# The first channel mix of a turn goes ahead of the slot numbers of the pair before, on VectorE

## The edit

In each turn VectorE's program had the label and slot work of the pair scattered in that turn first, and the first channel mix behind it. Now the mix, with the two waits that stand ahead of it, comes first. No instruction is added or taken away.

```diff
                         placing = O and not (isinstance(o, int) and o == 0)
-                        if placing:
-                            label(o - 1)
-                            pick_slots(o - 1)
                         if K:
                             after(dve, mix_pool, "diff", k)
                             after(dve, mix_pe, "r", k - 1)
                             mix("v", k)
+                        if placing:
+                            label(o - 1)
+                            pick_slots(o - 1)
                         if O:
                             add_attention(o)
```

## The computation

```python
def reference(x, ...):
    h = _L0_tok_ref(x, ...)                    # frames, DFT, mel, log, DCT, projection to 192
    h = h + _L0_attn_ref(_layernorm(h), ...)
    h = h + _L0_ffn_ref(_layernorm(h), ...)
    return h

def _L0_attn_ref(x, ...):
    xx = jnp.pad(x, ((0, 0), (1, 0), (0, 0)))[:, :-1, :]
    xk = x * time_mix_k + xx * (1.0 - time_mix_k)      # and xv, xr in the same way
    k, v, r = xk @ Wk.T, xv @ Wv.T, xr @ Wr.T
    y = _wkv(time_decay, time_first, k, v)             # a scan over the 500 frames
    return (jax.nn.sigmoid(r) * y) @ Wo.T

def _L0_ffn_ref(x, ...):
    h = jax.nn.relu(x @ Wr1.T + br1)
    score = h @ Wr2.T + br2
    _, idx = jax.lax.top_k(score, 2)
    w = softmax over the two chosen experts
    for e in range(8):
        out = out + w[..., e] * (relu(x @ W1[e].T + b1[e]) @ W2[e].T + b2[e])
```

## Where the time went without the edit

| | us |
|---|---|
| median of 3 executions (1176.97 to 1183.44) | 1177.68 |
| the profiled execution | 1176.97 |
| its span | 1175.1 |

### One profiled run, no edit

How to read it: one execution, slowest core, us unless ns; L and a number is a source line. 1 busy time by engine, 2 the same in 40 slices (tenths; PEclk the granted TensorE clock), 3 DMA queues, 4 the chain that set the end, 5 groups by cost and what they waited for, 6 DMA issues and landing times.

```text
span 1175.1 us, 19402 instructions
## 1 busy us (share of the span) xinstructions
PE 970.6 (83%) x5532; PEld 803.0 (68%) x5532; DVE 861.2 (73%) x1838; ACT 618.0 (53%) x967; POOL 454.5 (39%) x350
## 2 busy tenths in 40 slices
PE   3876987979888887535504999999999999999996
PEld 1434564645455453515304999999999999999996
DVE  2387987878789795846162878777778787778775
ACT  2355563546363534320223666666666666666664
POOL 0000007162524435252472444444444443444444
PEclk9988978887887878666656999999999999999998
DMA  3000103030201111413135766777767676767750
GB/s 105 16 14 1 41 0 91 4 86 9 70 25 49 46 29 52 126 55 98 50 108 173 166 161 163 168 168 167 173 168 167 159 163 170 170 165 171 171 156 2
DMA packets 119682, 119.74 MB, mean 102 GB/s; under 512 B 47175, under 2 KB 98579, under 8 KB 119455
## 3 DMA queue, kind: packets, MB, share of 16 engines
q1 hardware_dynamic: 87135, 93.55, 27.9%
q0 software_dynamic: 32448, 25.01, 12.7%
HBM read 85.52 MB, written 34.31 MB: 102 GB/s over the span
## 4 chain that ended last, share of the span: by engine, by line
PE 55%; DVE 13%; issue 12%; POOL 10%; ACT 6%; DMA 3%; SPq 1%; POOLq 0%; DVEq 0%; ACTq 0%
PE ps L625 22%; PE ps L636 13%; POOL slots L826 9%; PE ps L643 8%; PE ps L466 3%; DMA slots<-rows_s,posu 3%; DVE wkv_cols L920 2%; PE ps L603 1%; PE ps L604 1%; DVE wkv_cols L927 1%; PE ps L499 1%; PE ps L575 1%; PE ps L576 1%; DVE late_cols L958 1%; PE ps L500 1%
## 5 line engine op out<-in xcount | busy, mean ns | idle before, releaser
L860 POOL DMA_INDIRECT out_rows<-yb,ids x140 | 230.7, 1648 | 294.5 <-DMA out_rows<-yb,ids 227.0
L826 POOL DMA_INDIRECT slots<-rows_s,posu x128 | 184.7, 1443 | 181.1 <-issue 181.1
L625 PE MATMUL ps<-x_hi,w_ahl 128*128 128x256 f32 x1260 | 224.7, 287 | 1.7 <-DVE x_lo L1175 1.6
L466 PE MATMUL ps<-mixed_cols,late_cols 128*128 128x500 f32 x336 | 164.6, 647 | 27.4 <-DVE mixed_cols L912 26.2
L625 PEld LDWEIGHTS ps<-x_hi,w_ahl 128*128 128x128 f32 x1260 | 180.4, 191 | 3.9 <-ACT x_hi L774 2.0
L636 PE MATMUL ps<-w_s,midt_hi 128*128 x840 | 165.0, 345 | 0.0
L466 PEld LDWEIGHTS ps<-mixed_cols,late_cols 128*128 128x128 f32 x336 | 69.8, 214 | 113.5 <-issue 94.1
L636 PEld LDWEIGHTS ps<-w_s,midt_hi 128*128 128x128 f32 x840 | 144.2, 188 | 0.0
L794 ACT ACTIVATE y_lo<-ps,xb 128x192 f32<-128x192 f32 x140 | 59.0, 422 | 159.1 <-PE ps L643 159.1
L1210 DVE SCALAR_TENSOR_TENSOR midt_lo<-ps,midt_hi 128x512 fp32r<-128x512 f32 x210 | 138.1, 685 | 3.1 <-ACT midt_hi L804 0.9
L804 ACT ACTIVATE midt_hi<-ps 128x512 fp32r<-128x512 f32 x210 | 123.9, 590 | 17.1 <-PE ps L625 17.1
(11 more groups left out here) (163 smaller groups left out, 1712.3 us busy)
## 6 DMA issues: line engine op xcount, KB each, us to landing
w_raw<-in_w1a SPq DMA_DIRECT2D x70, 384.0 KB
w_raw<-in_w1b SPq DMA_DIRECT2D x70, 384.0 KB
xb<-slots SPq DMA_DIRECT2D x70, 196.0 KB
out_rows<-late_cols SPq DMA_DIRECT2D x8, 750.0 KB
w_s<-in_w SPq DMA_DIRECT2D x8, 576.0 KB, 6.2
xb<-slots SPq DMA_DIRECT2D x70, 64.0 KB
late_cols<-in_x SPq DMA_DIRECT2D x9, 390.6 KB
out_rows<-yb,ids POOLq DMA_INDIRECT x140, 5.0
```

Source lines behind the costliest of these rows:

```text
L466: mm = pe.matmul(ps[:, b, 0:FRAMES], w4_s[:, w, piece, :], src[:, blk, :], start=(k == 0), stop=(k == len(parts) - 1))
L625: mm = pe.matmul(dst, w_part, x_part, start=(k == 0), stop=(k == 4))
L826: pool.indirect_dma_start(out=slots, out_offset=bass.IndirectOffsetOnAxis(posu[:, k, g:g + 1], 0), in_=xrow[:, k, g, :], in_offset=None, b ...
L860: pool.indirect_dma_start(out=out, out_offset=bass.IndirectOffsetOnAxis(ids[j % 2][:, q:q + 1], 0), in_=yb[j % 2][:, q, :], in_offset=None ...
```

## Timing with the edit

The edit cost 0.64% of the run time.

The changed kernel took 1185.12 us as the median of 20 executions (1182.72 to 1187.68), the kernel before, in the same runs, 1176.99 us (1174.32 to 1183.44, 20 executions). The ratio is 1.0064, with a 95% interval of 1.0051 to 1.0077. So the changed kernel is 8.1 us slower between the medians and 7.5 us by the ratio (by the interval 6.0 to 9.1 us).

What follows compares the result with a forecast made beforehand. It took GpSimd's sixteen scatters and what waits for them to bound each turn; four delays of 1.9 us and one of 1.1 make 8.7, taken as 7.5: 1177.7 + 7.5 = 1185 us, with 1179.5 to 1189 us 8 times in 10.

Steps and rivals of the forecast that it cites:

- the scatters start later, and they pace the turn: GpSimd's sixteen scatters and what hangs on them bound a pair's turn of some 63 us; they start 1.9 us later.
- ScalarE's wait for the last scatters: ScalarE's copy of the rows really waits for the last scatter to land, about 4 us a turn.
- The term of the sum: Delay of slot numbers by the mix in five turns: four times 1.9 us and once 1.1 us, 8.7 us.
- the wait for TensorE's ranks: VectorE's 0.81 us wait amid label and slot work in one turn; the mix fills it, leaving 1.1 us delay.
- The cut: From 8.7 to 7.5 us, as some delay may be absorbed where another engine ends last.
- The earlier projection: TensorE's projection starts 1.6 us earlier, 2.4 us in one turn, but meets the scatter waits later, so shortens nothing.
- VectorE's wait for the first eight scatters: VectorE's second normalisation really waits for the scatters, about 5.5 us a turn.

## Afterwards

### Why the prediction was right

The prediction was 1185 us, slower by 8 us, because the slot numbers on VectorE, and behind them sixteen scatters on GpSimd, start later by the mix that now stands ahead of them. Measured were 1185.12 us against 1176.99 us.

**The cause: the scatters start later, and they pace the turn.** With the order of VectorE and TensorE left as before and only GpSimd delayed by 2.2 us between slot numbers and scatters in each of the five turns that both mix and place a pair, 11.2 us in all, the kernel took 13.1 us more (1188.48 against 1175.33 us). With the same two GpSimd instructions behind the scatters it took 1177.81 us, 1.8 us more by the ratio. In the changed kernel the delay is VectorE's mix: the five ways from the reciprocal, the last VectorE instruction that both kernels have in the same place, to the slot numbers sum to 19.89 and 20.05 us in two traces, before to 13.09 us. That is 6.8 to 7.0 us, inside the 6.0 to 9.1 us by which the timed kernel is slower. The remainder up to 8.1 us is not assigned; 0.9 us in the second trace is a VectorE multiplication that took 4.00 us instead of 1.72 in one turn more than before, because GpSimd's subtraction was under way (see the last section); traces of the other kernels show that in one to four of these turns.

**ScalarE's wait for the last scatters was the sign to read.** It was 15.8 us in four turns before and 15.6 us in the changed kernel: an engine that still waits as long for the same thing has been delayed with it. This is the instruction in the fifth turn of the kernel before, with the slot numbers and the last scatter of the same turn ahead of it (each engine's instructions in order of time):

```profile
303.98 0.17 DVE L1050 CAST posu<-posf 125x16 uint32<-125x16 f32 x1
...
331.23 1.96 POOL L826 DMA_INDIRECT slots<-rows_s,posu  x1 [0.30 <-issue]
...
335.62 1.48 ACT L719 ACTIVATE rows_s<-rows_s 125x1536 f32<-125x1536 f32 x1 [3.91 <-DMA slots<-rows_s,posu]
```

In the second of two profiled executions of the changed kernel the slot numbers of that turn end at 309.28 us, 5.1 us later than the 304.15 us of before, and the chain of waits goes on so (start, duration, what):

```profile
336.12 4.39 DMA slots<-rows_s,posu
...
340.54 0.05 ACT rows_s L719
```

The copy starts 4.9 us later than before. Of that, the order had cost 0.73, 1.69 and 1.94 us in three turns by then, 4.4 us, and 0.8 us is that the scatters of the first two of these turns took longer in this execution. The Trainium skill, in "Perfetto Trace Analysis", section "DMA Instruction — SWDGE (GPSIMD)", states that the profiled end of such an instruction is the end of its descriptors' making and not that of the transfer. The trace agrees: before, the last scatter ends on GpSimd at 333.19 us and has landed at 335.60 us, 2.4 us later, and it is the landing that ScalarE waits for.

**The term of the sum was too large.** The delay of the slot numbers had been taken as four times 1.9 us and once 1.1 us, 8.7 us, and this was cut to 7.5 us for what might be absorbed. The first of the two traces of the changed kernel shows 0.73, 1.70, 1.78, 0.77 and 1.82 us in the five turns, 6.8 us. Two things were off. The mix was measured from its start to its end, 1.91 us, where the next instruction starts before that end: start to start it is 1.83 us or less. And the wait for TensorE's ranks, which a mix ahead of it fills, stood in two of the five turns and not in one: 0.98 us in turn 3 as well as the 0.81 us in turn 6. The cut made up for both by luck, not by reading.

**The earlier projection gave nothing.** TensorE's projection of the mix, which now starts earlier, was said to shorten nothing, and it did not: ScalarE's wait for it fell from 22.3 to 13.9 us in 180 to 445 us, and VectorE's wait for the first eight scatters rose from 22.2 to 27.6 us. ScalarE's wait before:

```profile
ACT wkv_cols L694 <- PE ps L466: 22.3, 3, 9.4
```

From the last scatter's end to VectorE's first instruction behind ScalarE's reciprocal a turn took 16.04 to 16.08 us before and 16.00 to 16.06 us after the change. With a second mix ahead of the slot numbers, and so the projection later than before, the kernel was 8.4 us slower by the ratio (interval 5.8 to 10.9 us), within which the change's 8.1 us lies.

**A wait was taken for room.** The sum had no term for the work that VectorE does behind the slot numbers. With an additional mix put there, I expected at most 1.5 us, because VectorE waits 5.5 us for the first eight scatters. No slot number comes later in that kernel, and it still lost 4.5 us. The wait did not take the mix in. It ended 1.2 to 1.4 us later after the slot numbers, and the statistics that ScalarE needs right behind its copy, which had 0.7 us to spare, then kept ScalarE waiting 1.5 us in three turns. The trace shows what went with it: the landing of the eighth scatter, 5.9 to 6.3 us after its instruction instead of 4.4 to 4.7, beside a store and a load that VectorE's adding of the attention's output releases and that now ran later; that these transfers are the cause is not shown. In the profiled execution some more was lost where GpSimd's subtraction held up a VectorE multiplication in four turns instead of one (see the last section). The change itself puts nothing into that room, so the forecast did not suffer.

**What moves a single execution.** The first profiled execution of the changed kernel (1178.7 us) shows 1.7 us more than before and not 8. Two parts of it have nothing to do with the order. The normalisation in the 98th microsecond, ahead of every moved instruction, starts in that trace at 95.42 us, before at 97.51: 2.1 us. TensorE's matmuls there, before and after the change:

```profile
73.64 8.84 PE L466 MATMUL ps<-mixed_cols,late_cols 128*128 128x500 f32 x14 [3.92 <-DVE mixed_cols L912]
```

```profile
72.59 7.80 PE L466 MATMUL ps<-mixed_cols,late_cols 128*128 128x500 f32 x14 [3.92 <-DVE mixed_cols L912]
```

The same fourteen matmuls take 8.84 and 7.80 us, behind the same 3.92 us of idle. TensorE's granted clock from 72 to 83 us was 0.69 of full speed before and 0.84 in this trace, so less of the stretch ran at the lower of the two levels. That is half of the 2.1 us; the other half, 1.05 us, lies ahead of these matmuls. And the scatters of turns 3 to 7 took 136.1 us in that trace and 138.2 us before, another 2.1 us. 6.80 - 2.1 - 2.1 leaves 2.6 us, near the 1.7 us of the spans. In the second trace the scatters take 138.0 us, as before, and the span is 6.3 us longer than before. These are differences between executions and not costs of the order: the second trace is of the same kernel.

### What to carry to other kernels

Look for the engine that waits for the same thing in every turn, and follow what it waits for back to its first instruction: work put ahead of that instruction costs its whole length in each turn, from start to start, less the waits that it fills, which have to be counted turn by turn. A wait is not room of its own length: read how close the work behind it is to the next engine that needs it, and which transfers the work ahead of it releases, since these run beside what is waited for. To show that a late start is the cause and not the new order, delay the start on an engine whose program is otherwise untouched, and put the same delay behind it as the control; and take a second trace where one execution differs from the timed ones by half the effect.

### What the runs showed of the hardware

**GpSimd's scatters are longer beside some of VectorE's work, and a subtraction and a mix hold each other up.** An undisturbed scatter instruction takes 1.22 us, with 0.30 us to the next. In the first trace of the changed kernel, while VectorE ran its two later mixes and a running sum (311.88 to 318.89 us):

```profile
310.55 1.22 POOL L826 DMA_INDIRECT slots<-rows_s,posu  x1 [0.30 <-issue]
312.07 2.15 POOL L826 DMA_INDIRECT slots<-rows_s,posu  x1 [0.30 <-issue]
314.53 1.51 POOL L826 DMA_INDIRECT slots<-rows_s,posu  x1 [0.30 <-issue]
316.34 1.39 POOL L826 DMA_INDIRECT slots<-rows_s,posu  x1 [0.31 <-issue]
318.04 1.88 POOL L826 DMA_INDIRECT slots<-rows_s,posu  x1 [0.30 <-issue]
320.22 1.23 POOL L826 DMA_INDIRECT slots<-rows_s,posu  x1 [0.30 <-issue]
```

So the length of sixteen scatters depends on what they run beside: 26.4 to 27.8 us where the slot numbers came 3.8 us later, 27.3 to 27.9 us before. With a pause of two subtractions added on GpSimd, the one of 512 columns took 1.95 us beside a mix of VectorE and 1.05 us beside its statistics, and the smaller part of that mix 1.52 us where it usually takes 0.73 us:

```profile
310.65 1.52 DVE L923 SCALAR_TENSOR_TENSOR mixed_cols<-late_cols,chan_s,mixed_cols 128x500 f32<-128x500 f32 x1
```

The Trainium skill, in "SBUF — State Buffer", section "SBUF: two separate sides", describes a pair of ports that VectorE, in an operation with two inputs in SBUF among others, and a GpSimd operation that reads SBUF lock against each other for a whole instruction. The durations of the mix and the subtraction agree with that. For the scatters only the coincidence in time is shown.

**VectorE's multiplication of 1500 columns waits for GpSimd's subtraction, and the other way round.** The third VectorE instruction behind ScalarE's reciprocal, a multiplication (L963), took 4.00 us instead of 1.72 in one turn of the kernel before, in one turn of the changed kernel's first trace and in two of the second. Beside it stands GpSimd's difference of neighbouring frames. Turn 6 of the kernel before:

```profile
415.74 2.69 POOL L839 TENSOR_TENSOR late_cols<-mixed_cols 128x1500 f32<-128x1500 f32 x1 [19.40 <-PE ps L576]
```

```profile
416.01 4.00 DVE L963 SCALAR_TENSOR_TENSOR late_cols<-late_cols,wkv_cols 128x1500 f32<-128x1500 f32 x1
```

In turn 3 of the same trace VectorE started first, by 0.02 us, and it was the subtraction that took longer:

```profile
225.20 1.72 DVE L963 SCALAR_TENSOR_TENSOR late_cols<-late_cols,wkv_cols 128x1500 f32<-128x1500 f32 x1
```

```profile
225.22 4.24 POOL L839 TENSOR_TENSOR late_cols<-mixed_cols 128x1500 f32<-128x1500 f32 x1 [19.67 <-PE ps L576]
```

This holds in all eight traces. In the 25 cases in which such a multiplication (L963 or its twin L958) started while the subtraction was under way, it took 4.00 to 4.20 us and ended 1.57 to 1.59 us after the subtraction; the 103 others took 1.72 us. So the two exclude each other as the mix and the subtraction above do. Where VectorE loses 2.28 us to it, most comes back, since otherwise a later instruction of the same turn (L990) takes 1.5 us instead of 0.2 us, and then ends with the subtraction: from L954 to the reciprocal it is 16.7 us instead of 15.8, 0.9 us net. Which of the two comes first is decided by tenths of a microsecond, and this is one of the things by which executions of the same kernel differ.
